# A graph network on eight cores: stores reordered by finish, the last unit normalised by tiles and halves, last normalisations moved to VectorE, instruction orders rearranged

**Profiler page.** How to read it: one execution, slowest core, us unless ns; L and a number is a source line. 1 busy time by engine, 2 the same in 40 slices (tenths; PEclk the granted TensorE clock), 3 DMA queues, 4 the chain that set the end, 5 groups by cost and what they waited for, 6 DMA issues and landing times.

```text
span 234.7 us, 3399 instructions; the slowest of 8 cores (233.2 to 234.7 us)
## 1 busy us (share of the span) xinstructions
PE 219.4 (93%) x1156; PEld 167.2 (71%) x1156; DVE 160.6 (68%) x379; ACT 133.4 (57%) x305; POOL 80.6 (34%) x65
## 2 busy tenths in 40 slices
...
DMA packets 6897, 11.56 MB, mean 49 GB/s; under 512 B 1248, under 2 KB 2400, under 8 KB 6880
## 3 DMA queue, kind: packets, MB, share of 16 engines
...
## 4 chain that ended last, share of the span: by engine, by line
PE 84%; ACT 5%; DMA 4%; DVE 2%; issue 2%; SPq 1%; DVEq 0%; ACTq 0%
PE bank_p L475 26%; PE bank_g L711 12%; PE bank_u L711 12%; DMA att<-in_w_l 4%; PE bank_g L483 3%; PE bank_g L482 3%; PE bank_g L475 2%; PE bank_y L475 2%; PE bank_u L475 2%; PE bank_y L668 2%; PE bank_y L669 2%; PE bank_y L672 2%; PE bank_g L750 2%; PE bank_g L628 1%; ACT squares L873 1%
## 5 line engine op out<-in xcount | busy, mean ns | idle before, releaser
L1275 POOL TENSOR_TENSOR x_l<-x,x_h 128x512 fp32r<-128x512 f32 x12 | 15.8, 1340 | 62.1 <-ACT x_h L951 62.1
L711 PE MATMUL bank_g<-att,y_out_late 128*128 128x512 f32 x64 | 28.8, 593 | 0.1
L711 PE MATMUL bank_u<-att,y_out 128*128 128x512 f32 x64 | 28.7, 592 | 0.0
L1180 DVE TENSOR_SCALAR att<-k_exp,ab 128x512 f32<-128x512 f32 x32 | 22.3, 748 | 8.1 <-ACT k_exp L927 7.7
L828 ACT ACTIVATE z_h<-bank_p 128x512 fp32r<-128x512 f32 x14 | 8.4, 597 | 23.1 <-PE bank_p L475 19.8
L1046 DVE SCALAR_TENSOR_TENSOR z_l<-z_h,bank_p 128x512 fp32r<-128x512 f32 x14 | 9.6, 684 | 16.8 <-ACT z_h L828 16.7
L711 PEld LDWEIGHTS bank_g<-att,y_out_late 128*128 128x128 f32 x64 | 11.8, 189 | 12.6 <-issue 11.0
L711 PEld LDWEIGHTS bank_u<-att,y_out 128*128 128x128 f32 x64 | 11.6, 190 | 12.0 <-issue 11.8
L475 PE MATMUL bank_p<-xt_h,wg_h 128*128 128x256 f32 x64 | 18.2, 284 | 0.0
L475 PE MATMUL bank_p<-xt_h,wg_l 128*128 128x256 f32 x64 | 18.0, 281 | 0.0
L475 PE MATMUL bank_p<-xt_l,wg_h 128*128 128x256 f32 x64 | 18.0, 281 | 0.0
...
## 6 DMA issues: line engine op xcount, KB each, us to landing
...
```

The costliest lines, as they stand in the source:

```text
L711: mm = pe.matmul(b.t[:], y_out[pair][:, h, i, y_cols(layer, ot)], att[n][:, i, :], start=i == 0, stop=i == KD - 1)
L1180: nc.vector.tensor_scalar(att[n][:, i, :], k_exp[n][:], ab[:, pair, h, 0, i:i + 1], ab[:, pair, h, 1, i:i + 1], mult, vmax).then_inc(att_v ...
L1275: nc.gpsimd.tensor_tensor(x_l[pair][:, t, :], x_of(pair, layer)[:, t, :], f32(x_h[pair][:, t, :]), ALU.subtract).then_inc(x_lo.sem, 1)
```

**Old kernel.**

| What | Value |
|---|---|
| Median of 3 runs, device time | 237.37 us (237.31 to 237.72) |
| Profiled execution, its own time | 236.53 us |
| Its span (slowest of 8 cores) | 234.7 us (cores 233.2 to 234.7) |
| PE (TensorE) busy | 219.4 us, 93% |
| DVE (VectorE) busy | 160.6 us, 68% |
| ACT (ScalarE) busy | 133.4 us, 57% |
| POOL (GpSimd) busy | 80.6 us, 34% |
| Chain of waits that ended last | PE 84%, ACT 5%, DMA 4%, DVE 2%, issue 2% |
| Mean granted TensorE clock, slowest core | 0.985 |
| Stores of pair 0, median from issue to landing | 2.8 us |
| Stores of pair 1, median from issue to landing | 4.0 us |

**Computes.**

```python
def reference(x, adj, ...):                     # x (32, 256, 512), adj (256, 256)
    x = _layernorm(x + _L0_gnn_ref(x, adj, W_lang, W_grav, W_V, W_O, gate_logit, log_sigma))
    x = _layernorm(x + _L1_gnn_ref(x, wq, wk, adj, bm1))
    x = _layernorm(x + _L2_gnn_ref(x, wq, wk, adj, bm2))
    x = _layernorm(x + _L3_gnn_ref(x, adj, adj, bias3))
    return x

def _L0_gnn_ref(h, causal_mask, W_lang, W_grav, W_V, W_O, gate_logit, log_sigma):
    z_l, z_g, v = h @ W_lang.T, h @ W_grav.T, h @ W_V.T
    A_l = max(normalised(z_l) @ normalised(z_l).T, 0) * not_eye
    A_g = exp(-squared_distance(z_g, z_g) / (2 * sigma * sigma)) * not_eye
    K = w_l * row_stochastic(A_l * causal_mask) + (1 - w_l) * row_stochastic(A_g * causal_mask)
    return (K @ v) @ W_O.T

def _L1_gnn_ref(x, wq, wk, wm, bm):             # _L2_gnn_ref is the same
    scores = einsum('c,bcn->bn', wq, x)[:, None, :] + einsum('c,bcn->bn', wk, x)[:, :, None]
    att = softmax(where(scores > 0, scores, 0.01 * scores), axis=-1)
    agg = einsum('bcn,bmn->bcm', x, att)
    return relu(einsum('oc,bcm->bom', wm, agg) + bm[None, :, None])

def _L3_gnn_ref(x, support, kernel, bias):
    return einsum('bnf,nm->bmf', x, support * kernel) + bias

def _layernorm(x, eps=1e-05):                   # over the last axis, 512 long
    return (x - mean(x)) / sqrt(var(x) + eps)
```

**Modification.** The store of pair 1, half 0 is issued before that of pair 0, half 1. The units (0,0), (0,1) and (1,0) have both of their last tiles normalised on VectorE instead of one on VectorE and one on ScalarE. In the last unit (1,1) TensorE makes the second tile in two halves of 256 columns in two banks. VectorE takes the variance itself with bn_stats and bn_aggr, for the first tile as a whole and for the second by halves (LB, LC); ScalarE only takes Ln and Exp, and normalises the first tile; VectorE normalises the second. The lists of PE, ACT, DVE and POOL are rearranged in many places; a line of "..." stands for list lines and unchanged code left out.

```diff
--- before.py
+++ after.py
@@ -17,6 +17,8 @@
 MOST = 87.0
 SHIFT = 16.0
 LN_EPS = 1e-5
+LAST = (1, 1)
+NORMED_BY_DVE = {(0, 1), (1, 0), (0, 0)}
 SUMMED_BY_ACT = {'L3', 'STA'}
 EPS = 1e-8
 
@@ -24,51 +26,51 @@
 ORDERS = {
     "PE": """
...
-    ZG.0.2 ZG.0.3 GL.0.1 GG.0.0 RB.0.0 LT.0.1 RB.0.1 HB.0.0 GG.0.1 ZL.1.0 ZL.1.1 HB.0.1 ZL.1.2 ZL.1.3 KT.0.0 GL.1.0
...
-    U.0.0.0.0 KV.1.1 QT.0.0.1 DEN.0.0.0 U.0.0.0.1 YA.1.0.0 YB.1.0.0 U.0.0.1.0 QK.1.0.0 U.0.0.1.1 QT.1.0.0 DEN.0.0.1
...
-    U.1.0.1.0 QT.0.1.0 U.1.0.1.1 DEN.1.0.1 QK.0.1.1 U.0.1.0.0 DEN.0.1.0 QT.0.1.1 U.0.1.0.1 YA.1.1.0 YB.1.1.0
-    U.0.1.1.0 QK.1.1.0 YA.1.1.1 YB.1.1.1 QK.1.1.1 QT.1.1.0 U.0.1.1.1 QT.1.1.1 DEN.0.1.1 U.1.1.0.0 L3.0.0 DEN.1.1.0
-    U.1.1.0.1 U.1.1.1.0 DEN.1.1.1 U.1.1.1.1 L3.1.0 L3.0.1 L3.1.1
+    ZG.0.2 ZG.0.3 GL.0.1 GG.0.0 RB.0.0 LT.0.1 RB.0.1 HB.0.0 GG.0.1 ZL.1.0 ZL.1.1 ZL.1.2 HB.0.1 ZL.1.3 GL.1.0 KT.0.0
...
+    YB.1.1.0 U.0.1.1.0 QK.1.1.0 YA.1.1.1 YB.1.1.1 QT.1.1.0 QK.1.1.1 U.0.1.1.1 DEN.0.1.1 U.1.1.0.0 QT.1.1.1 L3.0.0
+    DEN.1.1.0 U.1.1.0.1 U.1.1.1.0 DEN.1.1.1 U.1.1.1.1 L3.1.0 L3.0.1 L3.1.1
     """,
     "ACT": """
...
-    V.0.2 V.0.3 XT.1.0 XT.1.1 ZG.0.2 GE.0.1 GL.0.0 ZG.0.3 XT.1.2 GL.0.1 GG.0.0 XT.1.3 GG.0.1 HE.0.0 ZL.1.0 ZL.1.1
-    HE.0.1 ZL.1.2 ZL.1.3 GE.1.0 KT.0.0 KT.0.1 GL.1.0 ZG.1.0 GE.1.1 ZG.1.1 ZG.1.2 ZG.1.3 KV.0.0 KVN.0.0 XS.0.0.0
...
-    V.1.3 YA.0.0.1 KT.1.0 KT.1.1 YB.0.0.1 DH.0.0.0 QK.0.0.1 KV.1.0 KVN.1.0 XS.1.0.0 TB.0.0.1 KV.1.1 DEN.0.0.0
-    KVN.1.1 YA.1.0.0 XS.1.0.1 YB.1.0.0 STA.0.0.0 A2.0.0 NRM.0.0.0 DH.0.0.1 XS.0.1.0 QK.1.0.0 TB.1.0.0 DEN.0.0.1
...
-    STA.1.0.1 YA.1.1.0 NRM.1.0.1 YB.1.1.0 XS.1.1.1 STA.0.1.0 NRM.0.1.0 YA.1.1.1 QK.1.1.0 YB.1.1.1 XS.0.2.0 DH.0.1.1
-    QK.1.1.1 TB.1.1.0 TB.1.1.1 DEN.0.1.1 DH.1.1.0 DEN.1.1.0 L3.0.0 STA.0.1.1 DH.1.1.1 STA.1.1.0 DEN.1.1.1 NRM.1.1.0
-    NRM.0.1.1 L3N.0.0 XS.0.2.1 STA.1.1.1 NRM.1.1.1 L3.1.0 L3.0.1 L3N.1.0 L3N.0.1 L3.1.1 L3N.1.1
...
+    V.0.2 V.0.3 XT.1.0 XT.1.1 ZG.0.2 GE.0.1 GL.0.0 ZG.0.3 GL.0.1 GG.0.0 XT.1.2 XT.1.3 ZL.1.0 HE.0.0 ZL.1.1 GG.0.1
+    ZL.1.2 HE.0.1 A2.0.0 ZL.1.3 GE.1.0 KT.0.0 KT.0.1 GE.1.1 GL.1.0 ZG.1.0 ZG.1.1 ZG.1.2 ZG.1.3 KV.0.0 KVN.0.0 GL.1.1
...
+    STA.1.0.1 YA.1.1.0 NRM.1.0.1 XS.1.1.1 YB.1.1.0 STA.0.1.0 NRM.0.1.0 YA.1.1.1 XS.0.2.0 YB.1.1.1 QK.1.1.0 TB.1.1.0
+    DH.0.1.1 DEN.0.1.1 QK.1.1.1 TB.1.1.1 DH.1.1.0 STA.0.1.1 DEN.1.1.0 NRM.0.1.1 DH.1.1.1 STA.1.1.0 DEN.1.1.1
+    NRM.1.1.0 L3.0.0 XS.0.2.1 STA.1.1.1 NRM.1.1.1 L3.1.0 L3.0.1 L3.1.1 L3N.1.1 LR.1.1
     """,
     "DVE": """
...
-    AV.1.0.1.0 RES.1.0.0 AV.1.0.1.1 STA.1.0.0 DL.1.0.1 AV.0.1.0.0 AV.0.1.0.1 QM.0.1.1 QK.0.1.1 RES.1.0.1 DL.0.1.0
-    NRM.1.0.0 STA.1.0.1 RES.0.1.0 AV.0.1.1.0 AV.0.1.1.1 NRM.1.0.1 STA.0.1.0 QM.1.1.0 QK.1.1.0 NRM.0.1.0 A2.0.0
-    QM.1.1.1 QK.1.1.1 DL.0.1.1 AV.1.1.0.0 AV.1.1.0.1 RES.0.1.1 STA.0.1.1 DL.1.1.0 AV.1.1.1.0 L3.0.0 AV.1.1.1.1
-    RES.1.1.0 STA.1.1.0 DL.1.1.1 NRM.1.1.0 NRM.0.1.1 RES.1.1.1 STA.1.1.1 L3N.0.0 L3.1.0 NRM.1.1.1 L3.0.1 L3.1.1
-    L3N.0.1 L3N.1.0 L3N.1.1
...
+    AV.1.0.1.0 RES.1.0.0 STA.1.0.0 AV.1.0.1.1 QM.0.1.1 NRM.1.0.0 DL.1.0.1 AV.0.1.0.0 AV.0.1.0.1 QK.0.1.1 RES.1.0.1
+    DL.0.1.0 STA.1.0.1 A2.0.0 RES.0.1.0 AV.0.1.1.0 NRM.1.0.1 STA.0.1.0 AV.0.1.1.1 QM.1.1.0 QK.1.1.0 NRM.0.1.0
+    QM.1.1.1 QK.1.1.1 DL.0.1.1 AV.1.1.0.0 AV.1.1.0.1 RES.0.1.1 STA.0.1.1 DL.1.1.0 AV.1.1.1.0 AV.1.1.1.1 RES.1.1.0
+    STA.1.1.0 DL.1.1.1 L3.0.0 NRM.1.1.0 NRM.0.1.1 RES.1.1.1 STA.1.1.1 L3.1.0 NRM.1.1.1 L3N.0.0 L3.0.1 L3N.1.0 L3.1.1
+    L3N.0.1 LB.1.1 LC.1.1 L3N.1.1
     """,
     "POOL": """
...
-    V.1.0 V.1.1 V.1.2 V.1.3 DS.0.0.0 XS.1.0.0 DS.0.0.1 XS.1.0.1 XS.0.1.0 DS.1.0.0 XS.0.1.1 DS.1.0.1 DS.0.1.0
...
     """,
     "SP": """
...
-    WG.0.1 WG.0.2 WG.0.3 X0.0.0 X0.0.1 XT.1.0 XT.1.1 XT.1.2 XT.1.3 X0.1.0 X0.1.1 BI.0.0 ST.0.0 ST.0.1 ST.1.0 ST.1.1
+    WG.0.1 WG.0.2 WG.0.3 X0.0.0 X0.0.1 XT.1.0 XT.1.1 XT.1.2 XT.1.3 X0.1.0 X0.1.1 BI.0.0 ST.0.0 ST.1.0 ST.0.1 ST.1.1
     """,
 }
 ORDERS = {e: [(t[0],) + tuple(int(x) for x in t[1:]) for t in (w.split(".") for w in text.split())]
@@ -234,6 +236,7 @@
         log_var = sb("log_var", [P, PAIRS, 2, 2, NT])
         rstd = sb("rstd", [P, PAIRS, 2, 2, NT])
         row_sum, sq_sum = sb("row_sum", [P, PAIRS, 2, 2, NT]), sb("sq_sum", [P, PAIRS, 2, 2, NT])
+        stats_late = sb("stats_late", [P, 2, 6])
         squares = sb("squares", [P, NT, D])
         neg_mean, mean_rstd = sb("neg_mean", [P, PAIRS, 2, 2, NT]), sb("mean_rstd", [P, PAIRS, 2, 2, 1])
 
@@ -286,6 +289,7 @@
         wov_in = [sem(f"wov_loaded_{k}") for k in range(KD)]
         wg_in = [sem(f"wg_loaded_{k}") for k in range(KD)]
         x_loaded = [sem("x_loaded_0"), sem("x_loaded_1")]
+        last_half, last_stats, last_var, last_rstd = sem("last_half"), sem("last_stats"), sem("last_var"), sem("last_rstd")
         stored = [sem("stored_0"), sem("stored_1")]
 
         wl_hi, wl_lo = Signal(sem("wl_hi"), "ACT", ("WL",)), Signal(sem("wl_lo"), "DVE", ("WL",))
@@ -454,7 +458,10 @@
             def store(pair, h):
                 for j in range(NT):
                     t = NT * h + j
-                    done = (normed, normed_1)[j][1]
+                    by_act = j == 1 and (pair, h) not in NORMED_BY_DVE
+                    if (pair, h) == LAST:
+                        by_act = j == 0
+                    done = (normed_1 if by_act else normed)[1]
                     sp.wait_ge(done.sem, done.after(pair, ("L3N", h)))
                     sp.dma_start(out[pair, :, t, :], x2[pair][:, t, :]).then_inc(stored[h], 16)
 
@@ -746,6 +753,14 @@
                 wait_normed(pair, 2, h)
                 for mt, b in enumerate(u_banks(pair, h)):
                     take(b, pair, ("L3", h))
+                    if mt and (pair, h) == LAST:
+                        pe.wait_ge(yb[1].free, len(yb[1].count.keys))
+                        for m, into, done in zip(HALF, (b, yb[1]), (b.full, last_half)):
+                            for t in range(NT):
+                                mm = pe.matmul(into.t[:, m], a2[:, t, mt * P:(mt + 1) * P], x_after(pair, 1)[:, NT * h + t, m],
+                                               start=t == 0, stop=t == NT - 1)
+                            mm.then_inc(done, 1)
+                        continue
                     for t in range(NT):
                         mm = pe.matmul(b.t[:], a2[:, t, mt * P:(mt + 1) * P], x_after(pair, 1)[:, NT * h + t, :],
                                        start=t == 0, stop=t == NT - 1)
@@ -866,6 +881,12 @@
 
             def rstd_of(s, pair, key, h):
 
+                if key[0] == "L3" and (pair, h) == LAST:
+                    act.wait_ge(neg_mean_known[s].sem, neg_mean_known[s].after(pair, key))
+                    act_own.link(act, nc.scalar.activation(log_var[:, pair, s, h, 0:1], mean_var[:, pair, s, h, 0, 1:2], ACT.Ln,
+                                                           bias=eps_col[:, 0:1]))
+                    nc.scalar.activation(rstd[:, pair, s, h, 0:1], log_var[:, pair, s, h, 0:1], ACT.Exp, scale=-0.5).then_inc(rstd_known[s].sem, 1)
+                    return
                 if key[0] in SUMMED_BY_ACT:
                     act.wait_ge(neg_mean_known[s].sem, neg_mean_known[s].after(pair, key))
                     x = x1[pair] if key[0] == "KV" else x2[pair] if key[0] == "L3" else x_after(pair, key[1])
@@ -890,7 +911,18 @@
 
             def l3n(pair, h):
                 act.wait_ge(rstd_known[1].sem, rstd_known[1].after(pair, ("L3", h)))
+                if (pair, h) == LAST:
+                    t, scale, minus = x2[pair][:, NT * h, :], rstd[:, pair, 1, h, 0:1], mean_rstd[:, pair, 1, h, 0:1]
+                    act_own.link(act, nc.scalar.activation(minus, neg_mean[:, pair, 1, h, 0:1], ACT.Copy, scale=scale))
+                    nc.scalar.activation(t, t, ACT.Identity, bias=minus, scale=scale).then_inc(normed_1[1].sem, 1)
+                    return
                 normalise_1(1, pair, ("L3", h), h, x2[pair])
+
+            def last_rstd_of(pair, h):
+                act.wait_ge(last_var, 1)
+                act_own.link(act, nc.scalar.activation(log_var[:, pair, 1, h, 1:2], mean_var[:, pair, 1, h, 1, 1:2], ACT.Ln,
+                                                       bias=eps_col[:, 0:1]))
+                nc.scalar.activation(rstd[:, pair, 1, h, 1:2], log_var[:, pair, 1, h, 1:2], ACT.Exp, scale=-0.5).then_inc(last_rstd, 1)
 
             def kv(pair, h):
                 rstd_of(0, pair, ("KV", h), h)
@@ -969,7 +1001,7 @@
             def l3(pair, h):
                 rstd_of(1, pair, ("L3", h), h)
 
-            schedule("ACT", {"XA": xt_split_half, "WA": split_wl_half, "WL": split_wl, "WS": split_wov, "WG": split_wg, "WO": fold, "SM": constants,
+            schedule("ACT", {"LR": last_rstd_of, "XA": xt_split_half, "WA": split_wl_half, "WL": split_wl, "WS": split_wov, "WG": split_wg, "WO": fold, "SM": constants,
                              "XT": xt_split, "ZL": project("ZL", z_h, z_whole), "ZG": project("ZG", z_h, z_whole),
```

(107 more changed lines are left out.)

2 lines of the change are left out of this document (added).

**Effect.** The edit saved 1.3% of the run time.

| | Before | After |
|---|---|---|
| Median of 4 runs each, device time | 237.34 us (237.14 to 237.72) | 234.39 us (234.15 to 234.41, and one of 240.57) |
| Ratio after to before | | 0.987, 95% interval 0.985 to 0.989 |
| Profiled execution, its own time | 236.53 us | 234.15 us |
| Its span, slowest core | 234.7 us | 232.3 us |

The changed kernel is 2.95 us faster, 1.3%. Taken again in a later set of runs, beside the kernel before, it had a ratio of 0.9919 (0.989 to 0.9948), which is 1.9 us of some 237 us. The two intervals only touch, so the gain is better put as 2 to 3 us than as 2.95 us.

What follows compares the result with a forecast made beforehand. The prediction took the kernel as bound by TensorE nearly from end to end, then by a tail. Savings of 1.2 + 0.7 + 0.8 - 0.3 = 2.4 us gave 235.0 us, between 233.4 and 237.0.

Steps and rivals of the forecast that it cites:

- counted 0.8 us for it: Final stores: issued in finishing order with the last one nearly alone, the last store lands sooner, saving 0.8 us.
- TensorE's gap: Before the spread of q_most: most of a 1.5 us TensorE wait for late VectorE closes, saving 1.2 us.
- The gaps of 3 us that were feared: Projections of pair 1: rearranged lists with ScalarE's moved adjacency copy might open TensorE gaps, giving 238.0 us; slower: 0.10.
- The last unit: Tail after TensorE: the end of the last normalisation moves from 230.5 to about 229.8 us, saving 0.7 us.
- the half tile: Last unit on VectorE: two half tiles, bn_stats at half of 0.69 us each and bn_aggr of 0.16 us.
- The deduction of 0.3 us: Whole change: 0.3 us taken off the saving for more semaphores and smaller operations.

**Why the prediction was right, and which step of it was wrong.**

**The time.** The prediction was 235.0 us, 2.4 us less than before, in a range of 233.4 to 237.0 us. The measured median is 234.39 us, 2.95 us less (ratio 0.987, 0.985 to 0.989); taken again, the ratio was 0.9919 (0.989 to 0.9948), 1.9 us less.

**The main cause.** The last store lands sooner after the last normalisation because the stores ahead of it are already out of the DMA engines. In the median of the cores that time fell from 4.63 to 3.17 us, 1.46 us of the 2.14 us that the core medians show from the first work of pair 1 on (ScalarE's first copy of its z_h). Two runs isolate it. With only the old order of the stores put back into the changed kernel it rose to 4.68 us with all else in place, and the timed kernel was as slow as before (1.0011, 0.9988 to 1.0034). On the same chip the changed kernel with the new order, and only its last unit handled as before, had 0.9917 (0.9886 to 0.9948). With four stores left out of the kernel before and nothing else touched, that time fell from 4.63 to 3.36 us (ratio 0.9945, 0.9922 to 0.9967). The prediction had this step and counted 0.8 us for it; it was mis-sized by almost half.

**It takes two parts of the change together.** With only the order of the stores changed, the kernel before stayed at 1.0016 (0.9986 to 1.0047). There the first tile of pair 1, half 0 was normalised only after VectorE had taken the sums of the last unit, at 227.2 us, no sooner than those of pair 0, half 1. The changed kernel has both on VectorE and ahead of those sums, and they leave at 223.8 us. The new order then keeps SyncE from waiting for the other unit first. With these two parts alone, old lists and old last unit, the ratio was 0.9937 (0.9914 to 0.996), and the time from the last normalisation to the end 3.69 us.

A lone store still needs some time. On the slowest core of the changed kernel the last store, of 256 KB, landed 2.5 us after its issue, the shortest of its eight; before, the last one took 3.8 us. The Trainium skill, "DMA: Bandwidth & Descriptors", section "Anatomy of one DMA", gives about 2.0 us of fixed cost per DMA, most of it the write receipt, for the queue of GpSimd; with its rate of 436 GB/s an estimate is 2.6 us. The trace, which is of SyncE's queue, has 2.5 us.

**The step that failed: TensorE's gap.** The prediction took it that most of a wait of 1.5 us in front of the spread of q_most would close and counted 1.2 us. The gap is still there, 1.4 us, now in front of the spread of k_col. VectorE is no longer late with the low part of the adjacency, but ScalarE's list had its copy of x (XS.0.2.0) moved in front of the last two copies of y. In the changed kernel:

```profile
187.99 1.58 DVE L1153 TENSOR_SCALAR x<-x,neg_mean,rstd 128x512 f32<-128x512 f32 x1
...
189.60 1.06 ACT L983 ACTIVATE x_h<-x 128x1024 fp32r<-128x1024 f32 x1 [0.78 <-DVE x L1153]
190.56 0.64 ACT L941 ACTIVATE y_out_late<-bank_p 128x258 f32<-128x258 f32 x2
...
191.09 0.20 ACT L947 ACTIVATE k_col<-qs 128x4 f32<-128x4 f32 x1
...
191.35 0.65 PE L614 MATMUL bank_p<-ident,k_col 128*128 128x128 f32 x4 [1.42 <-ACT k_col L947]
```

ScalarE stands 0.78 us waiting for the normalisation on VectorE, then copies x for 1.06 us, then y, and only then makes k_col. That normalisation took 1.58 us, beside a sum of GpSimd; one of the same shape took 0.54 us at 211.5 us, with GpSimd idle. The error was to follow only the engine that the profile had named. The operations that the new list places ahead on the other feeder set the same gap again.

**What the lists gave.** From the first z_h of pair 1 to TensorE's end, 0.35 us in place of the 1.2 us (166.72 to 166.37 us in the median of the cores). With the old lists in the changed kernel this stretch took 0.7 us more. With the new lists alone in the kernel before it took only 0.2 us less, and the time did not change (0.9989, 0.997 to 1.0008). The stretch cut in two shows why these differ. Up to the start of L3.1.0 it took 156.8 us before and with the old lists in the changed kernel, 156.2 us in the changed kernel and 156.3 us with the new lists alone: there the lists give 0.5 to 0.7 us. From the start of L3.0.1 to TensorE's end it took 6.83 us before, and 7.10, 7.14 and 7.10 us in the changed kernel, in it with the old lists, and with the new lists alone: each of the three loses 0.3 us again. L3.1.0 between them takes 3.1 us in all four. One piece of the gain has a name, a wait of 0.24 us for ScalarE's gravity copy that is gone; the rest was not traced to a cause. The gaps of 3 us that were feared from ScalarE's copy of the adjacency did not open.

**The last unit.** The prediction had the last normalisation 0.7 us sooner after TensorE; it was 0.33 us (5.17 to 4.84 us). The term that was mis-sized is the half tile. It was counted at half of 0.69 us for an addition or bn_stats, and took 0.41 to 0.43 us; bn_aggr took 0.21 us instead of 0.16 us. The Trainium skill, "VectorE: DVE Perf Modes", section "The TRN2 errata", gives (N + 151)/0.96 ns for an f32 addition of N elements; an estimate from that page is 0.42 us for 256 and 0.69 us for 512. The trace agrees, with 0.42 and 0.68 us.

With the last unit handled as before and the rest changed, the last normalisation came after 4.33 us, sooner than with the halves. ScalarE was then free when the last sums were ready, whereas before it was still on another unit. So this step is 0.84 us gained by taking ScalarE off the other units, and 0.51 us given back by the rework. What the halves and the single tile bring is that the two last stores leave 2 us apart: from the last normalisation to the end it takes 3.17 us, against 4.06 us with the last unit as before. By the medians of the cores the rework is worth between nothing and 0.4 us: from TensorE's end to the end of the span it was 8.39 us without it and 8.01 us with it in the changed kernel, and 8.02 and 7.98 us with the old lists. The timed runs, 0.9917 without it and 0.987 and 0.9919 with it, not taken side by side, do not settle it.

**The deduction of 0.3 us** was meant for semaphores and small operations. What was lost is the 0.3 us late in TensorE's work (6.83 to 7.10 us), most of it a wait that the last part shows.

**The sum.** Predicted were 1.2 + 0.7 + 0.8 - 0.3 = 2.4 us; the medians of the cores show 0.35 + 0.33 + 1.46 = 2.14 us, and the slowest cores of the two traces 234.7 - 232.3 = 2.4 us. That the sum came out close is luck: the gap did not close, and the landing gained nearly twice its share. The medians of the timed runs differ by 2.95 us. Part of what is beyond the traces is that the profiled execution of the kernel before was 0.8 us below its own median, and that of the changed one 0.2 us. Another part may be single cores that in a burst end far later than the median (5.4 us after the last normalisation before, 6.1 us with the old order of the stores), while after the change the latest was 3.8 us. How much that is worth in the timed runs was not measured.
